# Decoder layer: the value product of a half-chunk issued one half-chunk later, with rings of four

### What is the reference?

```python
q = (x @ Wq).reshape(b, lq, H, DK).transpose(0, 2, 1, 3)        # H = 16, DK = 64
kv = (y @ Wkv).reshape(b, lkv, 2, H, DK).transpose(2, 0, 3, 1, 4)
k, v = (kv[0], kv[1])
atten = jax.nn.softmax(jnp.einsum('bhid,bhjd->bhij', q, k) * SCALE, axis=-1)
res = jnp.einsum('bhij,bhjd->bhid', atten, v)
res = res.transpose(0, 2, 1, 3).reshape(b, lq, H * DK)
out = res @ Wproj + bproj
```

### Which lines change?

In the place of the value product of half-chunk i, TensorE issues that of half-chunk i-1; the last one of a batch moves into step 0 of the next batch, and that of the last batch behind the loop. `phi` and `plo` get four buffers, and ScalarE's wait for a free one is counted by four. VectorE normalises the first half of a batch's output in step 23 (it was 22) and the second half in step 0 of the next batch (it was step 23).

```diff
+    RING = 4
-        phi = [early(f"phi{i}", [KP, HW[0]], F16) for i in range(3)]
-        plo = [early(f"plo{i}", [KP, HW[0]], F16) for i in range(3)]
+        phi = [early(f"phi{i}", [KP, HW[0]], F16) for i in range(RING)]
+        plo = [early(f"plo{i}", [KP, HW[0]], F16) for i in range(RING)]
...
+            def weigh_before(b, i):
+
+                if i > 0:
+                    weigh(b, i - 1)
+                elif b > 0:
+                    weigh(b - 1, CHUNKS - 1)
...
                         if m == 1:
-                            weigh(b, i)
+                            weigh_before(b, i)
                         maximum(b + 1, j)
                         j += 1
                     if n < 2:
-                        weigh(b, i)
+                        weigh_before(b, i)
...
             for b in range(B):
                 half(b)
+            weigh(B - 1, CHUNKS - 1)
...
-                wait(act, pv_done, CHUNKS * b + i - 2)
-                act.activation(phi[i % 3][:, 0:HW[g]], src, ACT.Exp).then_inc(phi_ready, 1)
+                wait(act, pv_done, CHUNKS * b + i - RING + 1)
+                act.activation(phi[i % RING][:, 0:HW[g]], src, ACT.Exp).then_inc(phi_ready, 1)
...
-                    if i >= CHUNKS - 2:
-                        normalise(b, i - CHUNKS + 2)
+                    if i == CHUNKS - 1:
+                        normalise(b, 0)
+                    if i == 0 and b > 0:
+                        normalise(b - 1, 1)
...
+            normalise(B - 1, 1)
```

More of the change, by code:

```diff
@@ L678, in weigh @@
                     o = ACC[g][:, a * P:a * P + E + 1]
-                    pe.matmul(o, phi[i % 3][:, rows], hi, start=(c == 0 and a == 0), stop=False, skip_group_check=True)
-                    pe.matmul(o[:, 0:E], phi[i % 3][:, rows], lo, start=False, stop=False, skip_group_check=True)
-                    ins = pe.matmul(o, plo[i % 3][:, rows], hi, start=False, stop=(c == KC - 1),
+                    pe.matmul(o, phi[i % RING][:, rows], hi, start=(c == 0 and a == 0), stop=False, skip_group_check=True)
+                    pe.matmul(o[:, 0:E], phi[i % RING][:, rows], lo, start=False, stop=False, skip_group_check=True)
+                    ins = pe.matmul(o, plo[i % RING][:, rows], hi, start=False, stop=(c == KC - 1),
                                     skip_group_check=True)
                 ins.then_inc(pv_done, 1)
+            def weigh_before(b, i):
[3 more added lines that the diff above has]
+                    weigh(b - 1, CHUNKS - 1)
             def half(b):
@@ L1284, in low_parts @@
                 dve.wait_ge(phi_ready, CHUNKS * b + i + 1)
-                dve.tensor_tensor(plo[i % 3][:, 0:HW[g]], prob[i % 3][:, 0:HW[g]], phi[i % 3][:, 0:HW[g]],
+                dve.tensor_tensor(plo[i % RING][:, 0:HW[g]], prob[i % 3][:, 0:HW[g]], phi[i % RING][:, 0:HW[g]],
                                   ALU.subtract).then_inc(plo_ready, 1)
```

### What did one profiled run look like?

How to read it: one execution, slowest core, us unless ns; L and a number is a source line. 1 busy time by engine, 2 the same in 40 slices (tenths; PEclk the granted TensorE clock), 3 DMA queues, 4 the chain that set the end, 5 groups by cost and what they waited for, 6 DMA issues and landing times.

```text
span 765.1 us, 19319 instructions
## 1 busy us (share of the span) xinstructions
PE 726.2 (95%) x7812; PEld 546.4 (71%) x7812; DVE 587.3 (77%) x1223; ACT 551.3 (72%) x1124; POOL 41.7 (5%) x79
## 2 busy tenths in 40 slices
PE   7978999999999999999999999999999999997897
PEld 4844687767776777687768776877677777645596
DVE  4346889797979797979797979797979796328853
ACT  4424888888888888888888888888888879405231
POOL 3000000000000000000000000000000000022300
PEclk8556999999999999999999999999999999999999
DMA  7100062000000000000000000000000000000000
GB/s 164 69 2 31 1 175 78 32 2 31 2 32 2 31 2 32 2 32 2 31 3 32 2 32 1 32 2 32 1 2 2 2 2 2 27 5 1 1 2 25
DMA packets 9051, 18.39 MB, mean 24 GB/s; under 512 B 987, under 2 KB 4579, under 8 KB 8868
## 3 DMA queue, kind: packets, MB, share of 16 engines
q1 hardware_dynamic: 8036, 17.00, 7.2%
q10 hardware_dynamic: 928, 0.15, 0.2%
HBM read 16.24 MB, written 0.46 MB: 22 GB/s over the span
## 4 chain that ended last, share of the span: by engine, by line
PE 58%; DVE 19%; ACT 17%; issue 5%; POOL 0%; DVEq 0%; ACTq 0%
DVE mx L1271 8%; PE bank L661 7%; PE bank L662 6%; PE bank L663 5%; PE bank L639 5%; PE bank L680 5%; DVE plo L1285 5%; PE bank L682 4%; PE bank L681 4%; ACT phi L1088 4%; ACT prob L1086 4%; PE bank L838 3%; ACT cT L1000 2%; PE bank L591 2%; ACT kb L1043 2%
## 5 line engine op out<-in xcount | busy, mean ns | idle before, releaser
L1285 DVE TENSOR_TENSOR plo<-prob,phi 125x512 f16<-125x512 f32 (+1 forms) x384 | 236.1, 618 | 61.0 <-ACT phi L1088 58.5
L1086 ACT ACTIVATE prob<-bank 125x512 f32<-125x512 f32 (+1 forms) x384 | 210.4, 548 | 75.8 <-PE bank L663 72.7
L1271 DVE TENSOR_REDUCE mx<-bank 128x1 f32<-128x500 f32 x336 | 216.2, 671 | 3.5 <-PE bank L639 3.5
L1088 ACT ACTIVATE phi<-bank 125x512 f16<-125x512 f32 (+1 forms) x384 | 210.3, 548 | 0.0
L680 PE MATMUL bank<-cs,phi 125*128 125x97 f16 x1344 | 205.7, 207 | 0.5 <-DVE plo L1285 0.5
L682 PE MATMUL bank<-cs,plo 125*128 125x97 f16 x1344 | 204.9, 206 | 0.0
L681 PE MATMUL bank<-cs,phi 125*128 125x96 f16 x1344 | 204.3, 206 | 0.0
L681 PEld LDWEIGHTS bank<-cs,phi 125*128 125x128 f16 x1344 | 130.8, 97 | 31.7 <-issue 0.3
L680 PEld LDWEIGHTS bank<-cs,phi 125*128 125x128 f16 x1344 | 130.1, 97 | 27.7 <-DVE plo L1285 9.5
L661 PE MATMUL bank<-qhi,cT 97*125 97x512 f16 (+1 forms) x384 | 141.0, 367 | 1.0 <-ACT phi L1088 0.6
L639 PE MATMUL bank<-cT,qhi 96*128 96x500 f16 x336 | 130.2, 389 | 12.0 <-DVE mx L1271 10.5
(11 more groups left out here) (233 smaller groups left out, 902.4 us busy)
## 6 DMA issues: line engine op xcount, KB each, us to landing
cf<-in_ctx SPq DMA_DIRECT2D x16, 562.5 KB
fc<-in_L_ffn_fc2s SPq DMA_DIRECT2D x1, 2048.0 KB, 18.8
wkv<-in_L_xattn_Wkv SPq DMA_DIRECT2D x1, 768.0 KB, 8.8
wq<-in_L_xattn_Wq SPq DMA_DIRECT2D x1, 512.0 KB, 4.6
wproj<-in_L_xattn_Wproj SPq DMA_DIRECT2D x1, 512.0 KB, 11.2
x1p<-x SPq DMA_DIRECT2D x2, 224.0 KB
out<-res SPq DMA_DIRECT2D x2, 224.0 KB, 2.7
xin<-in_x SPq DMA_DIRECT2D x1, 224.0 KB
```

The source lines that it names most:

```text
L1086: act.activation(prob[i % 3][:, 0:HW[g]], src, ACT.Exp).then_inc(prob_ready, 1)
L1088: act.activation(phi[i % 3][:, 0:HW[g]], src, ACT.Exp).then_inc(phi_ready, 1)
L1271: dve.tensor_reduce(mx[:, j // GROUPS, j % GROUPS:j % GROUPS + 1], mx_bank(b, j)[:, 0:GW], X, ALU.max).then_inc(mx_done, 1)
L1285: dve.tensor_tensor(plo[i % 3][:, 0:HW[g]], prob[i % 3][:, 0:HW[g]], phi[i % 3][:, 0:HW[g]], ALU.subtract).then_inc(plo_ready, 1)
```

### How long did it take before?

| what | before |
|---|---|
| time, median of 3 runs | 766.14 us (765.95 to 767.61) |
| profiled execution: its own time | 766.8 us |
| profiled execution: span | 765.1 us |
| PE busy | 726.2 us, 95% |
| weight loads (PEld) busy | 546.4 us, 71% |
| DVE busy | 587.3 us, 77% |
| ACT busy | 551.3 us, 72% |
| value product, 1344 matmuls on each of three lines | 206 to 207 ns each, overlapping |
| `plo` subtraction, 384 times | 236.1 us, 618 ns each |
| the two exponentials, 384 times each | 210.4 and 210.3 us, 548 ns each |

### What did the forecast say?

The prediction took in-order TensorE to lose time waiting for VectorE's low parts. It counted 4 us direct and 3 us by shorter ScalarE waits, together 7 us, giving 759 us, between 749 and 767.

### Did it help?

Run time stayed within half a per cent, up by 0.23%.

| what | before | after |
|---|---|---|
| time, median | 766.48 us (13 runs) | 768.44 us (13 runs) |
| ratio to before | | 1.0023 (95% interval 1.0013 to 1.0034) |
| profiled execution: its own time, and its span | 766.8 us, 765.1 us | 767.97 us, 766.2 us |
| DVE busy, ACT busy | 587.3, 551.3 us | 589.0, 549.5 us |
| chain of waits, share of TensorE | 58% | 49% |

The change made the kernel about 2 us (0.2%) slower. The row of the profile that holds the weight loads of the first value-product line shows that the wait for the low parts is as good as gone: 0.2 us, where 9.5 us stood in the earlier trace rows.

The account below looks back on a forecast made before the run.

Parts of the forecast that it names:

- nothing is added: In the sixteen-batch loop: matmuls, exponentials and subtractions stay the same, and ScalarE's wait for a free weight buffer adds nothing.
- the wait for the low parts loses some 4 us: At TensorE's value product: weight loads waited 9.5 us in 32 places, partly hidden, so the direct loss is some 4 us.
- The place taken as the measure: The value product's weight load at 321.07 us: waited 0.31 us behind a streaming score matmul, only about 0.13 us lost.
- this loss would be won: At TensorE's value product: issuing the product of i-1 removes the wait for low parts, counted as 4 us direct.
- earlier scores would give 3 us more: At ScalarE, which waited 72.7 us for scores: earlier scores shorten its waits, counted as 3 us.
- freed time would turn into waits for the maxima: In the loop: much of what is freed turns into waits for row maxima, 10.5 us before, and other VectorE steps.
- The way that was named to the other side: At 15 batch boundaries: VectorE held up 1 us each by the later last product, giving 774 us; chance of slower 0.19.

### Why was the prediction wrong?

The forecast was 759 us, faster by 7; the kernel took 768.44 us against 766.48. The main cause is the order of the sizes, not the delay: a batch alternates value products of four tiles (0.52 us) and three tiles (0.39 us), and a delay by one puts each into the other's step (a step runs from the scores of one half-chunk to the next scores). With the sizes swapped alone, and no delay, the kernel took 768.10 us (ratio 1.0028, 1.0016 to 1.0040); with the delay, and one tile held back so that nearly all steps have the tiles of before, 767.25 us (ratio 1.0001). Behind a shorter step TensorE comes 0.13 us early to waits that other engines time, and loses what it had won; the longer step after it is paid in full. Where a wait stands behind a longer product, it shrinks by as much. The kernel's tables place TensorE's other work differently in odd and even batches: in an even batch three waits grow and three shrink, and the two cancel; in an odd batch three grow and one shrinks. That adds 0.14 us ahead of the query projection and 0.13 us, net, at the row maxima, and with 0.02 us given back elsewhere an odd batch takes 36.43 us instead of 36.19. Seven odd batches make 1.7 us.

- That nothing is added, since the matmuls are the same. Right for the sum and wrong for the steps, and this is the step of the forecast that failed: it never asked which product lands in which step. Both sizes, four tiles and three, stood in the kernel's code (`HALF_TILES`).
- That the wait for the low parts loses some 4 us, out of 9.5 us that the weight loads waited. The idea was right and the size too large: most of it is hidden behind the matmul that still streams. By the spacing of its starts TensorE lost 0.24 us in each of the even batches 0 to 12 and nothing in the odd ones from 1 to 13, 1.7 us in all; the very last product lost 0.65 us more. The place taken as the measure, 0.13 us lost of 0.31, was one of two per even batch that cost anything: a third waited 0.27 us and lost nothing, and so did nine in the last batch.
- That this loss would be won. It was not: with the low parts out of the way the scores waited 0.23 us for ScalarE's exponential a step or two later, in the same even batches. The two waits stood one behind the other, and the second took back all but 0.01 us of what the first gave.
- That earlier scores would give 3 us more through ScalarE, which waited 72.7 us for them. They gave none; that wait grew to 79.5 us, and it did so with the sizes swapped alone (79.5 us) but not with the delay alone (72.3 us). TensorE's own work is some 34 to 35 us of the 36.19 us of an odd batch, which leaves 1 to 2 us at most for earlier scores: a wait of an engine that isn't the limit is no reserve.
- That freed time would turn into waits for the maxima. These did grow, from 10.5 to 11.9 us, though for the sizes: with the sizes swapped alone they were 11.9 us as well, with the delay alone 10.6 us.
- The way that was named to the other side, VectorE held up by 1 us at each batch boundary, is not what happened. With the delay and the later normalisations in place, but the sizes of before, an odd batch lost 0.15 us, by output transposes that came early behind a shorter first step, and an even one won 0.12 us, at context transposes behind the longer last step of the batch before: the two nearly cancel.

What stays open: a delay by two half-chunks, which keeps each size in a step of its own kind without splitting a product, was not tried, nor were other places for the maxima, the query projection and the transposes. The run with the delay and a tile held back had six buffers; four were shown to cost nothing, six alone were not run.

### What carries over to other kernels?

Where an engine works in order and its own work fills some nine tenths of the loop, write down which sizes of work stand in each step before and after moving a piece. Here 0.13 us less ahead of a wait only lengthened the wait, and 0.13 us more ahead of one was absorbed by it; so what a swap costs is read from which waits stand behind the shorter pieces and which behind the longer (three against one in an odd batch, three against three in an even one). When pieces of two sizes alternate, a shift by one swaps them; keep the sum of each step by splitting the larger piece, as the run with one tile held back did, and then look for the wait that stands right behind the one removed.

### What did the runs show of the hardware?

The wait that a profile shows on a weight load need not be time lost. With the value products' sizes swapped between the steps and nothing else delayed, the weight loads of the value product waited 5.5 us for the low parts in 18 places instead of 9.5 us in 32, and TensorE lost as much as before, 0.24 us per even batch, by the spacing of its matmuls' starts. Its line among the waits of that run:

```profile
PEld bank L682 <- DVE plo L1294: 5.5, 18, 0.6
```

In step 14 of batch 6 before, the load waits 0.32 us for `plo`, and the matmul ahead of it streams for 0.21 us of that time:

```profile
322.53 0.38 PE L639 MATMUL bank<-cT,qhi 96*128 96x500 f16 x1
322.71 0.55 DVE L1285 TENSOR_TENSOR plo<-prob,phi 125x384 f16<-125x384 f32 x1
322.85 0.10 PEld L680 LDWEIGHTS bank<-cs,phi 125*128 125x128 f16 x1 [0.32 <-DVE plo L1285]
322.85 0.22 PE L680 MATMUL bank<-cs,phi 125*128 125x97 f16 x1
```

From one matmul's start to the next, 322.85 less 322.53, it is 0.32 us, of which 0.21 us is the first one's own time. So 0.11 us is lost where the wait shows 0.32.

The Trainium skill, "TensorE: Matmul & The Clock Gate", section "Step-by-step: what each phase is for", says that the next tile's weights load while the present tile's matmul runs. The trace agrees where nothing holds the load up, as in the next step of the same batch: the load starts with the score matmul at 323.94, takes 0.10 us, and is done before that matmul has streamed its 0.16 us and the next starts.

```profile
323.94 0.32 PE L663 MATMUL bank<-qhi,cT 96*125 96x384 f16 x1
323.94 0.10 PEld L680 LDWEIGHTS bank<-cs,phi 125*128 125x128 f16 x1
324.10 0.21 PE L680 MATMUL bank<-cs,phi 125*128 125x97 f16 x1
```
